# A two-layer graph network: layer 2 in parts of four and three tiles, layer 1's first sums ahead of its look-up, and a degree count with one Sign pass per tile on ScalarE

## What was changed

Layer 2's ten tiles are cut into parts of four, three and three, where there were five pairs. Matrix, message, filter and sums are made for a whole part, `spread` is held once and no longer twice, with one semaphore for each part, and a repeated target goes to a spare row of its own tile. In layer 1, TensorE and ScalarE do group 0 before they do the look-up and the rows of group 1. In the degree count ScalarE takes four tiles of ten instead of two, writes one Sign pass for each in place of Square and Relu, and TensorE gathers these in a second bank; VectorE takes the difference of neighbouring columns at the end.

```diff
-ACT_K = 2
+ACT_K = 4
...
-                nc.vector.tensor_scalar(t1[:, :], deg[:, 0:T + 1], 1.0, None, ALU.min)
-                steps.link(nc.vector.tensor_scalar(d_all[:, :], deg[:, 0:T + 1], 1.0, None, ALU.max))
+                steps.link(nc.vector.tensor_copy(q[:, :], sides[:, 0:T + 1]))
+                steps.link(nc.vector.tensor_tensor(q[:, :], q[:, :], sides[:, 1:T + 2], ALU.subtract))
+                steps.link(nc.vector.scalar_tensor_tensor(out=r[:, :], in0=q[:, :], scalar=0.5, in1=deg[:, 0:T + 1],
+                                                          op0=ALU.mult, op1=ALU.add))
+                nc.vector.tensor_scalar(t1[:, :], r[:, :], 1.0, None, ALU.min)
+                steps.link(nc.vector.tensor_scalar(d_all[:, :], r[:, :], 1.0, None, ALU.max))
...
-                    for j in range(tiles):
-                        if j == K - ACT_K:
-                            pe.wait_ge(act_hots_ready, g + 1)
+                    for j in range(min(tiles, K - ACT_K)):
                         last = nc.tensor.matmul(deg[:, 0:T + 1], hot_q[0:n, b, :, j], hot_r[0:n, b, j, :],
                                                 start=False, stop=last_of_all, skip_group_check=True)
+                    if tiles == K:
+                        pe.wait_ge(sides_ready, g + 1)
+                        for m in range(ACT_K):
+                            last = nc.tensor.matmul(sides[:, 0:T + 2], hot_q[:, b, :, K - ACT_K + m], side_r[:, b, m, :],
+                                                    start=False, stop=False, skip_group_check=True)
                     last.then_inc(hots_used, 1)
...
-                act.wait_ge(consts_set, CONSTS)
+                act.wait_ge(edges_set, 1)
                 with act.Fori(0, NG // 3) as i:
                     for b in range(3):
                         g = i * 3 + b
                         act.wait_ge(r_ready, g + 1)
                         for m in range(ACT_K):
                             at = K - ACT_K + m
-                            last = nc.scalar.activation(squares[:, m, :], iota_r[:, :], ACT.Square,
+                            last = nc.scalar.activation(side_r[:, b, m, :], edges_r[:, :], ACT.Sign,
                                                         scale=-1.0, bias=r_now[:, b, at:at + 1])
-                        last.then_inc(squares_ready, 1)
-                        act.wait_ge(squares_ready, g + 1)
-                        nc.scalar.activation(hot_r[:, b, K - ACT_K:K, :], squares[:, :, :], ACT.Relu,
-                                             scale=-1.0, bias=1.0).then_inc(act_hots_ready, 1)
-                        act.wait_ge(act_hots_ready, g + 1)
+                        last.then_inc(sides_ready, 1)
...
+                        if isinstance(g, int) and g == 0:
+                            x_norm(1, 1)
...
-                    x_norm(1, 1)
-                    groups(act, group)
+                    groups(act, group, first=1)
...
+                        if isinstance(g, int) and g == 0:
+                            look_up(1)
...
-                    look_up(1)
                     groups(pe, group, first=1)
...
+                PARTS = (range(0, 4), range(4, 7), range(7, 10))
+                TURNS = len(PARTS)
+                FIRST_BLOCK = [sum(len(q) * (len(q) + 1) // 2 for q in PARTS[:k]) for k in range(TURNS + 1)]
+                BLOCKS = FIRST_BLOCK[TURNS]
...
-                spread = buf("spread", [P, 2, K * P], I32)
-                same = buf("same", [P, 2, PAIRS, 3 * P])
+                spread = buf("spread", [P, K * P], I32)
+                same = buf("same", [P, 2, BLOCKS * P])
...
+                            sp.wait_ge(added, g * TURNS + (k + PACE))
                             sp.sem_inc(waited, 1)
-                            sp.wait_ge(compared, g * PAIRS + (k + 1))
+                            sp.wait_ge(compared, g * TURNS + (k + 2))
                             sp.sem_inc(waited, 1)
-                            sp.dma_start(spread[:, b, held],
-                                         dst_by_tile[at].partition_broadcast(P)).then_inc(spread_in[b], 16)
+                            sp.dma_start(spread[:, held],
+                                         dst_by_tile[at].partition_broadcast(P)).then_inc(spread_in[k], 16)
...
-                        for k, pair in enumerate(pairs(tiles)):
+                        for k, part in enumerate(parts(tiles)):
                             if k == 0 and ahead:
                                 pool.wait_ge(indices_staged, g + (look + 1))
                                 pool.wait_ge(normed_ready, g + 1)
                                 pool.sem_inc(waited, 1)
-                            for j in pair:
+                            for j in part:
                                 if j < ahead:
                                     gather(b, j, ahead_n)
-                            pool.wait_ge(sums_added, (g * PAIRS + k) * 32 + 16)
+                            pool.wait_ge(sums_added, g * (K * 16) + (part[0] * 16 + 16))
                             pool.sem_inc(added, 1)
                             if k == 0:
                                 pool.wait_ge(rows_picked, g + 1)
-                            pool.wait_ge(sums_ready, g * PAIRS + (k + 3))
+                            pool.wait_ge(sums_ready, g * TURNS + (k + 3))
                             pool.sem_inc(waited, 1)
-                            for j in pair:
+                            for j in part:
                                 pool.indirect_dma_start(
...
+                        dve.wait_ge(spread_in[k], g * 16 + 16)
+                        part = parts(tiles)[k]
+                        first = part[0] * P
+                        for m, j in enumerate(part):
+                            others, at = m * P + n, block_at(k, m)
+                            mine, theirs = key[0:n, b, j:j + 1], spread[0:n, first:first + others]
                             last = nc.vector.scalar_tensor_tensor(
-                                out=same[0:n, b, k, at:at + others], in0=theirs, scalar=mine,
+                                out=same[0:n, b, at:at + others], in0=theirs, scalar=mine,
                                 in1=before[0:n, (UNIT - 1 - m) * P:(UNIT - 1 - m) * P + others], op0=ALU.is_equal,
                                 op1=ALU.mult, accum_out=dup[0:n, j:j + 1])
                         last.then_inc(compared, 1)
...
-                        steps.link(nc.vector.tensor_scalar(way, mine, -1.0, spare_row[0:n, :], ALU.mult, ALU.add))
+                        steps.link(nc.vector.tensor_tensor(way, spare_rows[0:n, 0:tiles], mine, ALU.subtract))
...
                             stage_keys(g + 1, i + b, 1 - b, nxt, nxt_n)
-                        for k in range(PAIRS):
-                            if k < len(pairs(tiles)):
-                                send(g, b, k, pairs(tiles)[k], n)
-                            if k < len(pairs(nxt)):
+                        for k in range(TURNS):
+                            if k < len(parts(tiles)):
+                                send(g, b, k, parts(tiles)[k], n)
+                            if k < len(parts(nxt)):
                                 compare(g + 1, 1 - b, k, nxt, nxt_n)
                             if nxt and k == 0:
                                 node_stats(g + 1, i + b, 1 - b, nxt, nxt_n)
                             if k == 1:
                                 skip_part(g, i, b, tiles, n)
-                            if nxt and k == 2:
+                            if nxt and k == 1:
                                 norm(g + 1, i + b, 1 - b, nxt, nxt_n)
...
-                            if k == 3 and size(g + 1)[0]:
+                            if k == 1 and size(g + 1)[0]:
                                 norm(g + 1, 1 - b, *size(g + 1))
-                            if k == 4 and size(g + 1)[0]:
+                            if k == 2 and size(g + 1)[0]:
                                 node_norm(g + 1, 1 - b, *size(g + 1))
...
-                            if len(pair) == 2:
-                                nc.tensor.matmul(bank_[:, 0:2 * P], data[1], same_[:, P:3 * P],
-                                                 start=True, stop=False, skip_group_check=True)
-                            nc.tensor.matmul(bank_[:, 0:n], data[0], same_[:, 0:n], start=(len(pair) == 1),
-                                             stop=True, skip_group_check=True).then_inc(summed, 1)
-                            if to := pair_ahead(g, i, b, k, 1):
+                            for later in reversed(range(len(part))):
+                                cols, at = later * P + n, block_at(k, later)
+                                last = nc.tensor.matmul(part_sums[:, 0:cols], message[0:n, (b + k) % 2, later, :],
+                                                        same[0:n, b, at:at + cols], start=(later == len(part) - 1),
```

(93 more changed lines are left out.)

83 lines of the change are left out of this document (41 added, 42 removed).

## What the kernel has to compute

```
h = relu(layernorm(x))
deg = segment_sum(ones, src);  dis = where(deg > 0, deg ** -0.5, 0)
w = where(src == dst, 0, dis[src] * edge_weight * dis[dst])
x = x + segment_sum(w[:, None] * h[dst], src) + (dis * dis)[:, None] * h

h = relu(layernorm(x))
filt = silu(edge_attr_50 @ We1 + be1) @ We2 + be2
agg = segment_sum(h[src] * filt, dst)
x = x + h + silu(agg @ Wn1 + bn1) @ Wn2 + bn2
```

## The kernel as it stood

| | before |
|---|---|
| median of 3 executions | 3034.35 us |
| lowest, highest | 3030.41, 3063.82 us |
| profiled execution, its span | 3029.64, 3027.9 us |
| busy: POOL, DVE, PE, ACT | 77%, 59%, 52%, 32% |
| DMA rate over the span | 131 GB/s |
| degree count, by the rows of its loop | about 16 to 122 us |
| layer 1's first scatter-add, layer 2's last | 375 us, 2853 us |

### One profiled run, no edit

How to read it: one execution, slowest core, us unless ns; L and a number is a source line. 1 busy time by engine, 2 the same in 40 slices (tenths; PEclk the granted TensorE clock), 3 DMA queues, 4 the chain that set the end, 5 groups by cost and what they waited for, 6 DMA issues and landing times. The chain is left out here.

```text
span 3027.9 us, 38236 instructions
## 1 busy us (share of the span) xinstructions
PE 1587.1 (52%) x7069; PEld 1259.2 (42%) x7069; DVE 1786.5 (59%) x7613; ACT 983.8 (32%) x2441; POOL 2321.2 (77%) x2035
## 2 busy tenths in 40 slices
PE   5400144445444444544266666764667566656497
PEld 3300133334334333443245445543445454544396
DVE  9999665665665666766264555545554545454154
ACT  7588400101101101101043334433443344333264
POOL 8776588888888888888667777777777777777595
PEclk9855567667767767677555555556655756656599
DMA  4099654554554545544445455444545454544399
GB/s 146 20 382 412 237 95 84 99 96 83 95 97 87 95 86 98 94 84 94 76 98 105 100 111 108 101 101 99 119 100 105 101 120 101 107 98 98 95 413 396
DMA packets 262069, 396.23 MB, mean 131 GB/s; under 512 B 40424, under 2 KB 191488, under 8 KB 262016
## 3 DMA queue, kind: packets, MB, share of 16 engines
q1 hardware_dynamic: 124416, 291.52, 27.2%
q0 software_dynamic: 137600, 104.17, 26.5%
HBM read 214.32 MB, written 170.72 MB: 127 GB/s over the span
## 5 line engine op out<-in xcount | busy, mean ns | idle before, releaser
L1056 POOL DMA_INDIRECT m_table<-sums,sums_at x391 | 627.6, 1605 | 215.2 <-issue 159.7
L688 POOL DMA_INDIRECT z_table<-sums,sums_at x391 | 633.6, 1621 | 138.8 <-issue 131.2
L875 PE MATMUL head_p<-got,same 128*128 128x128 f32 x2186 | 359.0, 340 | 294.5 <-DMA got<-g_table,gather_at 294.2
L875 PEld LDWEIGHTS head_p<-got,same 128*128 128x128 f32 x2186 | 351.3, 254 | 327.8 <-issue 281.2
L1035 POOL DMA_INDIRECT got<-z_table,gather_at x391 | 391.1, 1000 | 122.4 <-issue 118.3
L885 PE MATMUL dis_p<-dis_all,x_hot 128*128 128x391 f32 x228 | 156.9, 859 | 532.8 <-DVE x_hot L778 532.8
L1279 PE MATMUL pair_sums<-same,message 128*128 128x256 f32 x390 | 215.1, 651 | 350.6 <-DVE message L1141 350.6
L669 POOL DMA_INDIRECT got<-g_table,gather_at x277 | 287.2, 1037 | 84.5 <-issue 84.5
L885 PEld LDWEIGHTS dis_p<-dis_all,x_hot 128*128 128x128 f32 x228 | 69.9, 327 | 588.1 <-DVE x_hot L778 540.2
L1141 DVE TENSOR_TENSOR message<-normed,filter_p 128x256 f32<-128x256 f32 x196 | 82.2, 419 | 375.4 <-PE filter_p L1263 267.6
L1279 PEld LDWEIGHTS pair_sums<-same,message 128*128 128x128 f32 x390 | 88.5, 282 | 456.6 <-issue 413.2
(11 more groups left out here) (173 smaller groups left out, 3684.1 us busy)
## 6 DMA issues: line engine op xcount, KB each, us to landing
z_table<-zt SPq DMA_DIRECT2D x39, 660.0 KB, 10.4
zr<-z_table SPq DMA_DIRECT2D x39, 660.0 KB, 7.0
rows_n<-in_x SPq DMA_DIRECT2D x39, 640.0 KB, 9.7
g_table<-gt SPq DMA_DIRECT2D x39, 640.0 KB, 8.6
spread<-in_src_by_tile SPq DMA_DIRECT2D x78, 320.0 KB, 3.7
m_table<-zeros SPq DMA_DIRECT2D x78, 320.0 KB, 4.4
spread<-in_dst_by_tile SPq DMA_DIRECT2D x195, 128.0 KB, 3.1
mn<-m_table SPq DMA_DIRECT2D x39, 640.0 KB, 12.1
```

What stands on the lines that cost most here:

```text
L688: pool.indirect_dma_start(z_table[:, :], bass.IndirectOffsetOnAxis(sums_at[0:n, b, j:j + 1], axis=0), sums[0:n, b, j, :], None, compute_op ...
L875: last = nc.tensor.matmul(to, same[0:n, b, k, at:at + n], got[0:n, b, unit[later], :], start=(later == m), stop=(later == len(unit) - 1))
L1056: pool.indirect_dma_start(m_table[:, :], bass.IndirectOffsetOnAxis(sums_at[0:n, b, j:j + 1], axis=0), sums[0:n, b, j, :], None, compute_op ...
```

## Forecast, written ahead of the run

GpSimd was taken to bound the kernel from layer 1's start to layer 2's end. The terms -10 - 54 + 3 - 12 + 2 = -71 us gave 2963 us, rounded towards caution to 2966 us; range 2946 to 2992 us.

## On the chip

Change in run time: -3.7%.

The changed kernel takes 2929.45 us (median of four executions, 2926.35 to 2929.72), the kernel before 3034.41 us beside it. The ratio, taken over all executions of both, is 0.963, with a 95% interval of 0.957 to 0.969.

| from the traces, us | before | after | difference |
|---|---|---|---|
| start of the node stage (VectorE's first instruction) | 147.46 | 137.81 | -9.7 |
| first scatter-add of layer 1 | 375.05 | 356.63 | -18.4 |
| last scatter-add of layer 1 | 1488.23 | 1469.87 | -18.4 |
| last scatter-add of layer 2 | 2853.36 | 2753.37 | -100.0 |

What follows compares the result with a forecast made beforehand.

Steps and rivals of the forecast that it cites:

- layer 2's steady waits: Layer 2, before GpSimd's scatter-adds: of 72 us of waits other than those at its end, some 54 us go.
- a dearer start: Layer 2's start: the first part has more tiles to prepare, plus 3 us.
- the degree count's loop gains nothing: Degree count: ScalarE's three groups take about 8 us with the table load, as long as VectorE's now; no gain.
- whether GpSimd waits for landed adds or for sums: Layer 2: 98 us are real waits, mostly for the previous pair's adds to land or its successor's sums to come.
- layer 2, waits after the last gather: Layer 2's end: about eleven waits of 2.6 us become six or seven, minus 10 us.
- layer 1, first add: Layer 1's start: the first add waits 16.3 us behind a look-up that group 0 doesn't need; minus 12 us.
- degree count up to layer 1's start: Degree count: the loop gains nothing and the new difference at the end costs 2 us.

## Review

### Why the prediction was right about what GpSimd waits for and too small in its sum

The prediction said that GpSimd binds layers 1 and 2, that longer parts would take away most of its waits in layer 2, and that in layer 1 the first add would come sooner. The runs bear this out. Three steps of its sum failed. It let 18 us of layer 2's steady waits stay and added 3 us for a dearer start (-51 us for both; measured -64.8). It had no term for the gathers themselves (-9.2). And it said that the degree count's loop gains nothing and the count costs 2 us more, where the count gave 9.3 us. The last was wrong in its mechanism, the first two in size.

**The main cause.** In layer 2 GpSimd issued an add every 1.9 us or a gather every 1.3 us, and otherwise waited, almost only for the adds of the part before to land. Where it waited longest in the kernel before (22 waits over 1.5 us between 1600 and 2700 us), the next add started 4.1 to 5.4 us after the last one's issue, and twice 6.8 and 7.7 us. Pairs put two gathers, 2.6 us, ahead of that wait, and the parts of four and three put five or four microseconds of them there. In what follows a wait is the idle time before an add above the usual gap of 0.30 us, and the middle of layer 2 runs from 60 us after its first add to its last gather. With the parts alone, and nothing else of the change, the kernel took 2949.6 us instead of some 3028 us on the same chip, and the waits in the middle of layer 2 fell from 62 us to 1. With all of the change but only two gathers ahead of each wait, 65 us of waits were there again and the kernel took 2999.7 us; with all of the change it had taken 2929.5. So it is what GpSimd issues ahead of the wait that pays, not the smaller number of waits. By the landing times of that run a third gather alone would still have left some 17 us; in the changed kernel the adds also landed sooner, for a reason that was not tested.

**What it was not.** The sums were not late: with pairs whose adds took a constant tile and waited for no sums, 56 of the 62 us stayed. The prediction had left open whether GpSimd waits for landed adds or for sums; it was the adds. Nor was it TensorE's clock. Between 1800 us and 2700 us (before) or 2600 us (after, and two gathers ahead) the mean granted clock, over stretches at its two levels of 1.2 and 2.4 GHz, was 0.61, 0.75 and 0.73 of the higher one. The rows of the three kernels, in this order, give busy time by engine and then the clock, DMA share and GB/s. The kernel before:

```profile
1800.00:2700.00 900.00, 576.00 (x2004) 433.62 (x2002) 460.42 (x2302) 359.33 (x939) 694.92 (x533) 0.61 0.51 106
```

The changed kernel:

```profile
1800.00:2600.00 800.00, 392.06 (x1725) 277.81 (x1725) 446.93 (x2101) 308.34 (x725) 647.48 (x501) 0.75 0.54 112
```

The changed kernel with two gathers ahead of each wait:

```profile
1800.00:2600.00 800.00, 366.58 (x1618) 260.54 (x1618) 412.37 (x1971) 286.10 (x671) 613.05 (x471) 0.73 0.50 104
```

The last of them has the higher clock and the waits of the kernel before. TensorE, the first sum in each row, was busy 64% of the time before and 49% after, and waited for others in either.

**Why adds land late with pairs.** In the timeline of the kernel before, the 22 waits over 1.5 us between 1600 and 2700 us began 1.9 to 8.2 us after the issue of the load of 660 KB that each group makes, which follows a store or copy of 640 KB. With the stores cut short, the waits in groups 2 to 20 (190 adds) fell from 37 to 31 us; with the load cut short too, to 15 us, and the kernel took 2997.4 us instead of 3038.7 on the same chip. So the two transfers together make more than half of it, and the rest is open. The Trainium skill, page "DMA: Bandwidth & Descriptors", section "SWDGE vs HWDGE vs iDMA", says that inside each DMA engine the transfers issued from GpSimd and those with descriptors made by hardware feed different queues, which are served in turn; the run with both cut short fits this, by these 22 us.

**The prediction's sum, term by term** (differences in us):

| term | predicted | by the traces |
|---|---|---|
| layer 2, waits of start and middle | -54 + 3 | -64.8 |
| layer 2, waits after the last gather | -10 | -7.5 |
| layer 2, the gathers themselves and their gaps | none | -9.2 |
| layer 1, first add | -12 | -9.1 |
| degree count up to layer 1's start | +2 | -9.3 |
| sum | -71 | -99.9 |

- *Layer 2's waits.* The forecast expected 54 of 72 us to go and gave no reason why 18 should stay. But layer 1 already showed, with parts of five and as few as three gathers ahead of a wait, some 20 us above the gap with 16 of them at its start, that is 4 us in all the rest. The prediction read these rows and didn't take them at their word. The start was no dearer with a first part of four tiles: its waits went from 9.5 to 6.4 us.
- *The end of layer 2.* Seven waits stand where eleven had stood, as forecast: five of 2.6 to 2.7 us, one of 1.4 and one of 4.85. The long one makes most of what the forecast had too much.
- *The gathers.* In a row of gathers the first took 1.01 us, the second 0.98 and the further ones 0.94; longer and so fewer rows of them made the gathers 8.0 us shorter, and the gaps before them 1.2 us. No term stood for it.
- *Layer 1's start.* The forecast took the look-up for 12 us of the first add's wait of 16.3. It waits 7.22 us now, and with the parts alone or the degree count alone, which keep the old order, it waited 15.8 and 16.9 us. What is left is a wait for the rows: TensorE's first product started at 349.54 us, released by the gathers, of which the last had been issued by 342.8 us.
- *The degree count* was the step that failed outright. It said that ScalarE's three groups take about 8 us, as long as VectorE's, and that the loop gains nothing. Twelve Sign passes back to back took 6.26 us, 0.52 each, not the 0.565 that half of 1.13 us for two Square passes had suggested: a single Square pass took 0.61 to 0.62 us, so the second had added only 0.52 as well. With the table load, which stayed in the loop, it is 7.58 us against VectorE's 7.99 before, 5 us in 13 turns. The other 4 us come from depth: VectorE now works up to three groups ahead, and so goes on to the node statistics before the slower engine is done. It left the loop at 111.04 us, not 120.42, and ScalarE ended its last group at 114.17 us. Taking the difference of neighbouring columns cost 1.8 us, as forecast with 2, and 1.8 us less were waited where the node stage opens. With the degree count alone the node stage opened 9.5 us sooner, and the ratio was 0.995 (0.992 to 0.998).

The remaining 5 us between the spans' difference of 100 and the medians' of 105 lie within the spread of the kernel before, 3030 to 3064 us.

### What to carry to other kernels

Where an engine issues transfers and must wait for its own earlier ones, price the wait by the landing time under load, and count what it issues between the last transfer of one batch and the wait of the next: two gathers (2.6 us) left 62 us of waits, three or four (4 to 5 us) left 1 us. If another stage of the same kernel runs with the larger batch, its row is the best forecast for the change. When one of two engines in a pipeline becomes the slower one, look at what the faster does after the loop: it gets there early by the depth of the buffers. And time a row of equal instructions by a long row, not by a pair.

### What the runs showed of the hardware that was not expected

**GpSimd's gathers kept step with VectorE's passes, and one stood for 65 us.** In the degree count of the kernel before, nearly each of GpSimd's fetches (its gathers of rows of `x`) took 2.36 us and with its gap 2.66 us, as long as VectorE needed for one group. In the changed kernel, from 21 to 43 us, VectorE's group took 2.20 us, and a fetch 1.90 us with the same gap; after that VectorE had to wait for TensorE once in three groups, and fetches took 0.95 to 2.37 us. And in the run of the pairs that don't wait for the sums, with the same code in this stage:

```profile
54.05 2.36 POOL L272 DMA_INDIRECT x_rows<-in_x,dst_i  x1 [0.30 <-issue]
56.72 64.70 POOL L272 DMA_INDIRECT x_rows<-in_x,dst_i  x1 [0.30 <-issue]
121.72 0.95 POOL L272 DMA_INDIRECT x_rows<-in_x,dst_i  x1 [0.30 <-issue]
...
170.15 0.20 DVE L517 MEMSET zt<- 128x30 f32 x4 [25.32 <-PEq L287]
```

One fetch stood until VectorE was through with its loop, the fetches behind it took 0.95 us each but came late, and the node stage opened at 170.15 us instead of 147.46. That is why this run took 3045.88 us, and why only its waits in layer 2 were read. In the profiled execution with short stores and loads a fetch took 40.7 us in the same loop, and the node stage opened at 158.95 us. The Trainium skill, page "SBUF — State Buffer", section "SBUF: two separate sides", says that while VectorE runs an instruction in a mode that takes the port pair it shares with GpSimd, GpSimd is locked out and cannot write descriptors. These rows fit, though none shows which ports a pass took. The page counts the wait to the end of the VectorE instruction, and here it went on over some 24 groups of them.

The other traces with the old loop had no fetch over 3 us, so this comes and goes. It may be part of why the kernel before spreads from 3030 to 3064 us and the changed one only from 2926 to 2930; in the three traces with the new loop the longest fetch was 2.7 us, and in that of the changed kernel VectorE stands 0.7 to 0.8 us once in three groups towards the loop's end. It was not shown that the new loop can't fall into it.
